# Attention over tiles: self part and residual through a TensorE identity product, new tile and statistics written in place

### What does this kernel compute?

```python
h = tok(x, ...)
h = jnp.concatenate([h, txt], axis=1)
h = h + attn(layernorm(h), W_Q, W_V, W_O)      # the change is here
h = h + ffn(layernorm(h), gate_w, gate_b, W1, b1, W2, b2)
```

### Which lines change?

TensorE adds `self_part` (weight x value plus residual) as a third product, an identity matrix times `self_part`, accumulating in the PSUM bank of the segments' part. VectorE then has one addition instead of two, and writes it straight into `h`. The statistics are read from `h` and written straight into `bn`. ScalarE's two copies and the semaphores y_sum, y_out and y_bnc are gone. GpSimd waits for the products of two tiles before instead of that tile's last addition.

```diff
-        new_h = [work[0:TP, 4328 + i * 256:4328 + (i + 1) * 256] for i in range(2)]
-        bn_u = [work[0:TP, 4840 + i * 24:4840 + (i + 1) * 24] for i in range(2)]
...
 # TensorE
                 if live(i):
-                    wait(pe, "y_sum", i - 1)
+                    wait(pe, "y_h", i - 1)
...
                     wait(pe, "y_dwt", i + 1)
-                    pe.matmul(ps[0:TP, 4 + p, 0:256], dwT[p], vseg, start=True, stop=True).then_inc(s["y_ps"], 1)
+                    pe.matmul(ps[0:TP, 4 + p, 0:256], dwT[p], vseg, start=True, stop=False)
+                    wait(pe, "y_self2", i + 1)
+                    pe.matmul(ps[0:TP, 4 + p, 0:256], ident[0:TP, 0:TP], self_part[p], start=False, stop=True).then_inc(s["y_ps"], 1)
 # ScalarE
-                if live(i - 1):
-                    m = i - 1
-                    wait(act, "y_h", m + 1)
-                    act.activation(unit(h[0:TP, :], m), grid(new_h[q], C), ACT.Copy)\
-                       .then_inc(s["y_out"], 1)
-                if live(i - 2):
-                    m = i - 2
-                    wait(act, "y_bn", m + 1)
-                    act.activation(unit(bn, m, 6), grid(bn_u[p], 6), ACT.Copy)\
-                       .then_inc(s["y_bnc"], 1)
 # GpSimd
                 if live(i):
-                    wait(pool, "y_h", i - 1)
+                    wait(pool, "y_ps", i - 1)
 # VectorE
                     if live(i - 1):
+                        m = i - 1
                         if half == 0:
-                            wait(dve, "y_h", i)
-                            wait(dve, "y_bnc", i - 2)
+                            wait(dve, "y_h", m + 1)
                         for b in (2 * half, 2 * half + 1):
-                            ins = dve.bn_stats(bn_u[q][:, b * 6:(b + 1) * 6], new_h[q][:, b * C:(b + 1) * C])
+                            ins = dve.bn_stats(unit(bn, m, 6)[:, b], unit(h[0:TP, :], m)[:, b])
...
-                    dve.tensor_tensor(far_part[p], far_part[p], ps[0:TP, 4 + p, 0:256], ALU.add).then_inc(s["y_sum"], 1)
+                    dve.tensor_tensor(h[0:TP, i * B * C:(i + 1) * B * C], far_part[p], ps[0:TP, 4 + p, 0:256], ALU.add)\
+                       .then_inc(s["y_h"], 1)
                 stats(1)
-                if live(i):
-                    wait(dve, "y_sum", i + 1)
-                    wait(dve, "y_self2", i + 1)
-                    wait(dve, "y_out", i - 1)
-                    dve.tensor_tensor(new_h[p], far_part[p], self_part[p], ALU.add).then_inc(s["y_h"], 1)
 
             pipeline(dve, attend, TT, 2, 2)
-            dve.wait_ge(s["y_out"], TT)
-            dve.wait_ge(s["y_bnc"], TT)
+            dve.wait_ge(s["y_bn"], TT)
```

More of the change, by code:

```diff
@@ L392, in build @@
         f_ps f_sb f_dve f_far f_carry f_vhi f_vsb f_exp f_pow f_dhi f_dw f_known f_u
-        y_dwr y_dps y_dwt y_ps y_far y_self y_self2 y_sum y_h y_bn y_out y_bnc
+        y_dwr y_dps y_dwt y_ps y_far y_self y_self2 y_h y_bn
         g_zero g_wps g_w g_xn g_tps g_t g_ps g_logit g_dve g_exp g_cw g_cwps g_cwt e_half
@@ L526, in _ @@
             sp.dma_start(b2_blk, ffn_b2).then_inc(s["d_ffn2"], 16)
-            sp.wait_ge(s["y_out"], TT)
+            sp.wait_ge(s["y_h"], TT)
             weights_down(0)
@@ L1125, in turn_in @@
                 act.activation(y_t[m % 2], ps[:, 4 + m % 2, 0:UN], ACT.Copy).then_inc(s["e_yt"], 1)
-            act.wait_ge(s["y_out"], TT)
+            act.wait_ge(s["y_h"], TT)
             for u in range(NU):
```

### Where does the old version spend its time?

How to read it: one execution, slowest core, us unless ns; L and a number is a source line. 1 busy time by engine, 2 the same in 40 slices (tenths; PEclk the granted TensorE clock), 3 DMA queues, 4 the chain that set the end, 5 groups by cost and what they waited for, 6 DMA issues and landing times.

```text
span 689.0 us, 9708 instructions
## 1 busy us (share of the span) xinstructions
PE 598.8 (87%) x3457; PEld 325.5 (47%) x3457; DVE 449.2 (65%) x1104; ACT 357.4 (52%) x826; POOL 39.5 (6%) x63
## 2 busy tenths in 40 slices
PE   4899999999999856795078749899999999999997
PEld 1444444444444423334045349755555555555554
DVE  0445665567777799665799957678655566655663
ACT  1244444457777746922244433465555666556663
POOL 0000000000000000000177600000000000000000
PEclk9799999999999975995555555599999999999999
DMA  5422422232220002000000004166666676666660
GB/s 148 105 63 64 169 62 66 75 111 64 63 63 1 0 1 79 1 0 5 19 11 1 0 1 149 76 222 229 227 227 232 233 260 234 244 244 243 242 237 21
DMA packets 30396, 77.46 MB, mean 112 GB/s; under 512 B 18331, under 2 KB 22200, under 8 KB 26488
## 3 DMA queue, kind: packets, MB, share of 16 engines
q1 hardware_dynamic: 30347, 76.83, 32.6%
HBM read 73.09 MB, written 3.74 MB: 111 GB/s over the span
## 4 chain that ended last, share of the span: by engine, by line
PE 73%; DVE 20%; ACT 3%; issue 2%; SPq 1%; DMA 0%; DVEq 0%; ACTq 0%
PE ps L868 14%; PE ps L879 14%; PE ps L595 9%; PE ps L632 8%; PE ps L623 7%; PE ps L892 4%; PE ps L757 3%; PE ps L889 3%; DVE work L1497 2%; PE ps L661 2%; DVE work L1480 2%; DVE work L1211 2%; PE ps L844 2%; DVE work L1486 1%; DVE work L1491 1%
## 5 line engine op out<-in xcount | busy, mean ns | idle before, releaser
L1119 ACT ACTIVATE vx<-ps,bias 128x448 f32<-128x448 f32 x232 | 127.9, 634 | 95.5 <-PE ps L868 95.5
L1612 DVE TENSOR_TENSOR vx<-vx 128x448 f32<-128x448 f32 x232 | 132.4, 621 | 63.6 <-ACT vx L1119 61.5
L1211 DVE TENSOR_TENSOR work<-work,vx 128x448 f32<-128x448 f32 x140 | 79.9, 620 | 49.9 <-ACT work L941 49.7
L868 PE MATMUL ps<-stack_f,wts_f 64*128 64x224 f32 x928 | 105.6, 367 | 1.4 <-DVE work L1517 0.8
L941 ACT ACTIVATE work<-ps,bias 128x448 f32<-128x448 f32 x140 | 78.9, 636 | 48.2 <-PE ps L623 48.2
L879 PE MATMUL ps<-vx 128*64 128x448 f32 x464 | 100.4, 552 | 0.0
L868 PEld LDWEIGHTS ps<-stack_f,wts_f 64*128 64x128 f32 x928 | 75.5, 187 | 33.3 <-ACT vx L1119 21.3
L623 PE MATMUL ps<-wts_f 64*128 64x448 f32 x280 | 70.5, 579 | 0.0
L595 PE MATMUL ps<-vx,wts_f 128*64 128x448 f32 x280 | 61.9, 581 | 9.4 <-DMA vx<-in_pair_dram 9.4
L632 PE MATMUL ps<-work,w_sb 128*64 128x448 f32 x280 | 58.6, 549 | 0.0
L879 PEld LDWEIGHTS ps<-vx 128*64 128x64 f32 x464 | 28.3, 136 | 43.0 <-issue 42.6
(11 more groups left out here) (221 smaller groups left out, 773.0 us busy)
## 6 DMA issues: line engine op xcount, KB each, us to landing
vx<-cw_rows SPq DMA_DIRECT2D x29, 1792.0 KB, 7.3
vx<-in_pair_dram SPq DMA_DIRECT2D x28, 291.0 KB, 3.3
vx<-in_pair_dram SPq DMA_DIRECT2D x56, 116.0 KB, 3.5
out_dram<-h SPq DMA_DIRECT2D x28, 112.0 KB
work<-in_table_dram SPq DMA_DIRECT2D x1, 1780.0 KB, 9.1
work<-in_table_dram SPq DMA_DIRECT2D x1, 839.0 KB, 4.3
cw_rows<-stack_f SPq DMA_DIRECT2D x7, 56.0 KB, 2.0
wts_f<-in_tok_w_dram SPq DMA_DIRECT2D x1, 320.0 KB, 2.9
```

The source lines that it names most:

```text
L868: mm = pe.matmul(ps[:, q, 0:UN].rearrange("p (n s c) -> p n s c", s=2, c=TP)[:, :, side], ew1_c[rows, e * HID:(e + 1) * HID], all_t[rows, ...
L1119: act.activation(act_g[e], ps[:, e % 4, 0:UN], ACT.Gelu, bias=eb1_sb[:, e:e + 1]).then_inc(s["e_g"], 1)
L1211: ins = dve.tensor_tensor(u3, u3, src, ALU.mult)
L1612: dve.tensor_tensor(g4, g4, cw_b[m % 2][:, :, e], ALU.mult).then_inc(s["e_gm"], 1)
```

### How fast was the old version?

| | |
|---|---|
| time, median of 3 runs | 690.6 us (689.64 to 691.37) |
| profiled execution: time / span | 690.81 us / 689.0 us |
| mean granted TensorE clock | 0.88 |
| PE busy | 598.8 us (87%) |
| DVE busy | 449.2 us (65%) |
| ACT busy | 357.4 us (52%) |
| POOL busy | 39.5 us (6%) |
| first GpSimd instruction of the loop to last VectorE add (L1497) | 342.4 to 396.3 us |

### What did the forecast say?

VectorE was taken to bound the loop at 1.79 us a tile, then GpSimd near 1.39 us; the earlier last addition plus 0.3 us gave 10 to 11 us, taken as 10: 680.6 us, range 678.8 to 688.5.

### Did it help?

Change in run time: -1.5%.

The changed kernel takes 679.84 us (median of 4 runs, 678.53 to 680.70) against 690.12 us before (4 runs); the ratio is 0.985, 95% interval 0.9823 to 0.9876: 1.2 to 1.8% less time.

The account below looks back on a forecast made before the run.

Parts of the forecast that it names:

- What VectorE gives up: Loop, VectorE: the second addition, about 0.6 us of each 1.79 us tile, disappears, leaving 1.2 us a tile.
- The next limit: Loop, after the change: GpSimd or TensorE limits next; GpSimd, when not waiting, starts a tile every 1.38 us.
- TensorE: 2.1 us a tile at half clock, 1.05 at full: Loop, TensorE with the identity product: 2.1 us a tile at half clock, slower than today, 1.05 us at full.
- The clock rises after two and a half tiles and stays: Loop, TensorE: gapless work raises the clock after some two and a half tiles; 1.05 of every 1.4 us keeps it.
- slower at half clock throughout: Loop: clock stays at half, TensorE sets 2.1 us, 28 tiles cost 0.3 us more each, 699 us; chance of slower 0.08.
- The sum: Whole loop: about 5 us at old or slower pace, tiles 4 to 28 at 1.39 us; last addition near 385.7.
- 0.3 us at the end of the statistics: After the loop's last addition: the end of the statistics gains 0.3 us more.
- allowance for a dip in the clock: Total: a little allowed for a clock dip, so 10 us is taken from a gain of 10 to 11 us.

### Why was the prediction right?

The forecast was 680.6 us (678.8 to 688.5); the measured time is 679.84 us, a ratio of 0.985 (0.9823 to 0.9876) to before.

**Main cause.** VectorE set the pace of the loop (busy 30.00 of 30.00 us in its middle), and the identity product takes the second of its two additions away. With the identity product alone, and ScalarE's copies kept, the kernel took 680.50 us (ratio 0.9857, 0.9832 to 0.9883); with the in-place writes alone it took 690.72 us (ratio 1.0006, 0.9993 to 1.002). A tile fell from 1.79 to 1.39 us, the loop from 53.9 to 43.9 us, and the part behind the loop stayed at 292.7 and 292.9 us.

**What VectorE gives up: about 0.6 us a tile, leaving 1.2.** Right. With GpSimd's addition left out of the changed kernel, VectorE alone sets the pace, 1.17 us. The prediction did not say why the removed addition held the engine 0.6 us when its last instance took 0.40. It read 0.69 us (the next instruction started after 0.61) because it ran beside GpSimd's addition: it overlapped that by some 0.4 us on each of the 27 tiles where it was long, and with GpSimd's addition left out of the kernel of before it took 0.41 us, a tile 1.50 us, and the kernel 683.70 us (ratio 0.9905, 0.9886 to 0.9923). So 0.28 us of each tile was a collision with GpSimd, and the change removes it together with the addition. VectorE's remaining addition has one input in PSUM. It runs beside GpSimd's product, in early tiles for up to 0.27 us also beside GpSimd's addition, and takes 0.40 to 0.42 us each time. The Trainium skill, "SBUF — State Buffer", section "Who interferes with whom", says that a VectorE instruction with two SBUF inputs contends with a GpSimd instruction that reads SBUF, and that one with at most one SBUF input doesn't (outside the two-port modes). These traces agree: beside GpSimd 0.69 us with two SBUF inputs, 0.41 us with one.

**The next limit is GpSimd at 1.38 us.** Right: read from GpSimd's additions of its first two tiles before (343.06 and 344.44), where it did not wait, it held in the changed loop at 1.39 us from the sixth tile on. GpSimd makes up the whole chain of waits in the middle of the loop after the change, and taking its addition away moved the pace to 1.17 us. So of the 0.6 us that VectorE gave up, only 0.4 reached the loop; the other 0.2 went to the new limit.

**TensorE: 2.1 us a tile at half clock, 1.05 at full.** Right: 2.11 us and 1.08 us in the kernel of before with an unused product of the same size added.

**The clock rises after two and a half tiles and stays.** Right, and it was the condition of the rest. The changed loop ran its first two tiles at 2.1 us, slower than the old pace, then the granted clock rose from 0.50 (1.2 GHz) to 1.00 (2.4 GHz) near 348 us, after TensorE had worked without a gap from 343.2 us, and held 1.00 to the loop's end. TensorE's records fill 28.85 of 30.00 us there, more than the 1.08 of each 1.39 us that its work takes; the ends of matmuls are modelled. The Trainium skill, "TensorE: Matmul & The Clock Gate", section "What's actually happening", says that the slow state is the default and that activity releases it. The trace agrees: the loop began at 0.50, and the clock rose after TensorE's first tiles without a gap. The kernel of before reached 1.00 near 349 us too, and fell back; what the added product did was to keep it there. But the higher clock is no gain of its own: with an unused product added to the kernel of before the clock also stayed at 1.00, and the kernel took 690.90 us (ratio 1.0017, 1.0004 to 1.0031), because VectorE still set the pace. That the changed loop would be slower at half clock throughout follows from the 2.1 us of its first tiles; no run held it there.

**The sum.** The last addition was forecast to end near 385.7 us and ended at 385.74. From VectorE's first addition on the terms fit: three tiles took 4.9 us (5 forecast), the other 25 took 34.4 us (25 x 1.39 = 34.8 forecast). Part of the end time is luck: the loop began 0.5 us earlier than before, so the loop itself won 10.1 us and not 10.6. Against the loop's start the first addition came 0.4 us later than before (4.17 us instead of 3.78), as it now waits for an identity product at half clock; the forecast had no term for that, and the earlier start hid it. The 0.3 us at the end of the statistics was 0.2: from the last addition's end to the first instruction of the layer norm 1.00 us before (396.28 to 397.28) and 0.80 after (385.74 to 386.54); with the in-place writes alone it was 0.68. The allowance for a dip in the clock wasn't used.

### What carries over to other kernels?

An addition of an SBUF tile can be moved off a saturated VectorE by an identity product into a PSUM sum that exists anyway; what it brings is bounded not by the time removed but by the next engine's own pace, read from tiles where that engine didn't wait (here 1.39 us, so 0.4 of the 0.6 us). Cost the product at both clocks of TensorE and ask which one the loop will have, from what the engine did in the trace before the clock rose and before it fell. Copies on an engine that was waiting for the limiting one brought nothing here, and a VectorE instruction that is longer in the loop than in its last instance should be looked at beside GpSimd.

### What did the runs show of the hardware?

- Additional work on TensorE was nearly paid for by its clock. In the kernel of before the clock rose near 349 us, fell near 352.5 us after stretches with TensorE busy 1.06 of 2.00 us, and stayed at 0.50 to 0.53, with TensorE busy 34.76 of 43.00 us; with an unused product more, TensorE was busy 30.40 of the same 43.00 us, the clock stayed at 1.00, and the loop took 0.9 us more.
- GpSimd's addition delays a VectorE addition with two SBUF inputs by 0.28 us (0.69 instead of 0.41 us), and isn't itself slowed in the records: 0.72 to 0.73 us in both kernels.
- The identical work behind the loop does not always take the same time. It took 292.7 to 293.0 us in four kernels (before, after, identity product alone, unused product added), with a granted clock of 0.88 to 0.90 in the 20 us that begin some 44 us behind the loop; it took 294.1 to 294.7 us, at 0.76 to 0.80, with the in-place writes alone and in the two kernels without GpSimd's addition. Each of these is one profiled execution. So what the total shows can differ by 1 to 2 us from what the loop won. Why the clock rose later there is open.
